# Norm beside the mask, maxima before the flags, the inversion in f16, and every low part of an expert on VectorE

**Profiler page.** The page is one execution under the profiler, slowest core; times in us unless marked ns, Lnnn a source line. Parts: engine busy times, 40 slices in busy tenths (PEclk is TensorE's granted clock), DMA queues, the critical chain, the costliest instruction groups (busy, mean ns, idle before and its releaser), DMA issues.

```text
span 579.1 us, 10447 instructions
## 1 busy us (share of the span) xinstructions
PE 536.2 (93%) x3003; PEld 307.3 (53%) x3004; DVE 436.3 (75%) x983; ACT 303.5 (52%) x514; POOL 212.3 (37%) x320
## 2 busy tenths in 40 slices
PE   7767999999999999999899999999999999999960
PEld 4746544444444443544464666666666666666630
DVE  2687879965887779879993678788778778878850
ACT  2570377964643465244493555555555555555530
POOL 3342313214243506210013255455455455545332
PEclk9879999999999999999999999999999999999995
DMA  7993204024001400150183145445445544544422
GB/s 248 364 397 132 75 19 149 1 99 139 1 1 55 164 1 0 47 209 1 45 312 117 55 80 90 87 75 88 91 72 86 94 74 79 88 87 75 70 37 36
DMA packets 32718, 57.02 MB, mean 98 GB/s; under 512 B 3624, under 2 KB 14120, under 8 KB 32688
## 3 DMA queue, kind: packets, MB, share of 16 engines
q0 software_dynamic: 8736, 20.45, 20.5%
q1 hardware_dynamic: 22368, 35.41, 17.3%
q10 hardware_dynamic: 1584, 0.79, 0.5%
HBM read 37.77 MB, written 18.87 MB: 98 GB/s over the span
## 4 chain that ended last, share of the span: by engine, by line
PE 52%; DVE 22%; ACT 8%; issue 6%; DMA 5%; SPq 2%; POOL 1%; DVEq 0%; POOLq 0%; ACTq 0%
PE ps L1532 24%; PE ps L1550 12%; PE ps L1425 7%; ACT w_sb L634 3%; PE ps L1437 3%; DVE junk L847 3%; DVE arena L1018 2%; PE ps L1541 2%; PE ps L1449 2%; DMA out<-room,ridx 2%; DVE room L872 2%; DMA w_sb<-in_L_ffn_sw 2%; DMA arena<-in_x 2%; DVE w_sb L998 2%; SPq L337 1%
## 5 line engine op out<-in xcount | busy, mean ns | idle before, releaser
L1532 PE MATMUL ps<-w_sb,room 128*128 x936 | 146.1, 312 | 2.6 <-DVE room L1180 2.6
L1532 PEld LDWEIGHTS ps<-w_sb,room 128*128 128x128 f16 x936 | 91.1, 98 | 56.5 <-issue 3.7
L1175 DVE SCALAR_TENSOR_TENSOR sw_sb<-arena,scl,sw_sb 128x1536 f16<-128x1536 f16 x39 | 71.0, 1820 | 47.8 <-ACT sw_sb L748 47.8
L546 POOL DMA_INDIRECT out<-room,ridx x39 | 63.9, 1638 | 96.7 <-issue 78.1
L1425 PE MATMUL ps<-sw_sb,arena 128*128 128x512 f32 x192 | 91.2, 610 | 5.0 <-DVE arena L1018 5.0
L748 ACT ACTIVATE sw_sb<-arena,scl 128x1536 f16 x39 | 61.4, 1575 | 45.0 <-PE ps L1550 42.2
L1550 PE MATMUL ps<-sw_sb,room 128*128 128x512 f16 (+1 forms) x351 | 82.2, 379 | 1.3 <-DVE room L1169 1.3
L1410 PE MATMUL ps<-arena 128*128 128x512 f16 x352 | 79.9, 379 | 0.2 <-DVE arena L1018 0.2
L1425 PEld LDWEIGHTS ps<-sw_sb,arena 128*128 128x128 f32 x192 | 33.0, 189 | 53.5 <-issue 43.8
L533 POOL DMA_INDIRECT room<-z_rows,gidx x39 | 40.9, 1048 | 41.6 <-POOL gidx L527 29.0
L1410 PEld LDWEIGHTS ps<-arena 128*128 128x128 f16 x352 | 33.9, 98 | 40.6 <-DVE arena L1018 1.2
(11 more groups left out here) (214 smaller groups left out, 816.6 us busy)
## 6 DMA issues: line engine op xcount, KB each, us to landing
w_sb<-in_L_ffn_w SPq DMA_DIRECT2D x16, 704.0 KB, 7.2
arena<-in_L_ffn_w SPq DMA_DIRECT2D x7, 768.0 KB, 7.5
out<-arena SPq DMA_DIRECT2D x17, 256.0 KB, 2.1
arena<-in_x SPq DMA_DIRECT2D x16, 256.0 KB, 5.5
z_rows<-room SPq DMA_DIRECT2D x4, 1024.0 KB, 5.6
w_sb<-in_L_ffn_sw SPq DMA_DIRECT2D x2, 1280.0 KB, 9.2
sw_sb<-in_L_ffn_sw SPq DMA_DIRECT2D x1, 1280.0 KB, 11.2
room<-in_ctx ACTq DMA_DIRECT2D x3, 256.0 KB, 3.3
```

Source lines behind the costliest of these rows:

```text
L546: gp.indirect_dma_start(out=out[:], out_offset=bass.IndirectOffsetOnAxis(ap=ridx[par][:], axis=0), in_=ysb[par], in_offset=None, compute_o ...
L1175: dve.scalar_tensor_tensor(w2hl[par][:, 1], w2_v[:, bass.ds(e, 1), :, :].rearrange("p a c n -> p (a c) n"), scl[:, 2, 0:1], w2hl[par][:, 0 ...
L1532: ins = pe.matmul(bank(EH + 2 * par + a)[:, 0:FI], zgT[par][:, hz, k, :], w13_v[:, bass.ds(e + E * a, 1), k, hw, :].rearrange("p a i -> p ...
```

**Timings so far.**

| | before |
|---|---|
| median of 3 runs | 581.62 us (580.97 to 584.64) |
| profiled execution | 580.86 us, span 579.1 us, mean granted clock 0.979 |
| TensorE busy (weight load) | 536.2 us, 93% (307.3 us) |
| VectorE busy | 436.3 us, 75% |
| ScalarE busy | 303.5 us, 52% |
| GpSimd busy | 212.3 us, 37% |
| TensorE busy from 260 to 300 us | 38.1 of 40 us |
| granted TensorE clock from 0 to 50 us | 0.90 |

**Task.**

```python
# for each of 4 batches of 512 rows x 512
sim = jnp.einsum('bhnd,bhmd->bnm', Q, K) / (jnp.sqrt(d) * H)      # from ctx_512
threshold = jax.lax.top_k(sim, int(n * 0.3))[0][:, :, -1:]        # the 153rd largest of 512
A = jax.nn.sigmoid(sim) * (sim >= threshold)
x = x + (1.0 - gamma) * _layernorm(x) + gamma * (A + swapaxes(A, -1, -2)) * 0.5

z = _layernorm(x)                                                  # 2048 tokens x 512
scores = softmax(z @ gate_w.T)                                     # 8 experts
topk_w, topk_idx = jax.lax.top_k(scores, 2); topk_w /= topk_w.sum(-1)
y = sum over the two of topk_w * (silu(z @ w1[e]) * (z @ w3[e])) @ w2[e]      # 352 wide
shared = silu(z @ sw1) * (z @ sw3) @ sw2                                      # 704 wide
out = x + y + shared
```

**Change tried.** The sum and the root for the shared weights move from the moves of batch 0 to either side of its mask. Two tiles of the picked entries are made by VectorE in one operation and counted by ScalarE; GpSimd multiplies only the other two. The maxima come before the flags, and in the periods the flags come one step later. The inversion works in f16, with four words (token and three parts of the weight) instead of two f32 words. VectorE makes the low part of all sixteen halves of experts. In the last step the first gathered rows are turned one chunk earlier, and the total for w2 is taken inside the first step of the loop.

```diff
-        qoh = in_room(0, INV_BUFS * P).rearrange("p (i q) -> p i q", i=INV_BUFS)
-        joh = in_room(INV_BUFS * P, INV_BUFS * 2 * ET).rearrange("p (i a j) -> p i a j", i=INV_BUFS, a=2)
+        qoh = in_room(0, INV_BUFS * P).bitcast(F16)[:, 0:INV_BUFS * P].rearrange("p (i q) -> p i q", i=INV_BUFS)
+        joh = in_room(INV_BUFS * P, INV_BUFS * 2 * ET).bitcast(F16).rearrange("p (i a j) -> p i a j", i=INV_BUFS, a=WORDS)
...
-        LAST_CUT, Z_CUT = 3, 3
+        ROWS_CUT, LAST_CUT, Z_CUT = 2, 4, 3
+        PUT_POOL, PUT_DVE = (2, 3), (0, 1)
-        POOL_JOIN, POOL_Z = {2: 1, 3: 6}, {2: 2, 3: 7}
+        POOL_JOIN, POOL_Z = {}, {}
-        HIGH_AT = {(1, 2): 0, (1, 4): 1, (1, 5): 2, (2, 0): 4, (2, 2): 5, (2, 4): 6, (2, 5): 7}
-        LOW_AT = {(1, 3): 0, (2, 0): 4, (2, 3): 5}
+        HIGH_AT = {(1, 2): 0, (1, 3): 1, (1, 4): 2, (2, 0): 4, (2, 2): 5, (2, 3): 6, (2, 4): 7}
+        LOW_AT = {(1, 3): 0, (1, 4): 1, (1, 8): 2, (2, 0): 4, (2, 3): 5, (2, 4): 6, (2, 8): 7}
...
 # GpSimd
-                for t in range(NT):
-                    gp.wait_ge(sm("under_end"), NT * b + t + 1)
+                for n, t in enumerate(PUT_POOL):
+                    gp.wait_ge(sm("under_end"), len(PUT_POOL) * b + n + 1)
                     gp.tensor_tensor(A[:, t, :], A[:, t, :], S[:, t, :], ALU.mult).then_inc(sm("entries_put"), 1)
...
-                    if b == 0:
-                        norm(0)
...
                         put_entries(b)
                         sigmoid(b)
+                        if b == 0:
+                            norm(0)
...
 # ScalarE
+            def count_under(b):
+                act.wait_ge(sm("moved"), b + 1)
+                for n, t in enumerate(PUT_DVE):
+                    act.wait_ge(sm("counted"), counted(b, MOVES - 1) + n)
+                    act.activation(bank(2 + n), S[:, t, :], ACT.Sign, bias=tD[:, t:t + 1], scale=-1.0,
+                                   accum_out=cnt[:, t:t + 1]).then_inc(sm("counted"), 1)
...
+            count_under(0)
             keep_ctx(1)
-            high_shared()
             keep_g(1)
             tanh(0)
+            high_shared()
...
+                        if s == 3:
+                            count_under(b + 1)
...
 # VectorE
             def pick(b):
...
-                for t in range(NT):
-
+                for t in PUT_POOL:
                     dve.tensor_scalar(A[:, t, :], S[:, t, :], tD[:, t:t + 1], None, ALU.is_lt, ALU.add,
                                       accum_out=cnt[:, t:t + 1]).then_inc(sm("under_end"), 1)
+                for t in PUT_DVE:
+                    dve.scalar_tensor_tensor(A[:, t, :], S[:, t, :], tD[:, t:t + 1], S[:, t, :], ALU.is_lt, ALU.mult).then_inc(sm("product_put"), 1)
...
 # the routing
-                    link(dve.tensor_copy(pair[:, s, 0, :], tok1[:]))
-                    link(dve.tensor_copy(pair[:, s, 1, :], r16[:, W0 + s, :]))
+                    follow(dve.tensor_copy(pair[:, s, 0, :], tok1[:]))
+                rest = r16[:, 8:8 + SLOTS, :]
+                link(dve.tensor_scalar(rest, r16[:, W0:W0 + SLOTS, :], 4096.0, None, ALU.mult))
+                for part in range(1, WORDS):
+                    link(dve.tensor_copy(pair[:, :, part, :], rest))
+                    if part + 1 < WORDS:
+                        link(dve.tensor_tensor(rest, rest, pair[:, :, part, :], ALU.subtract))
...
-                dve.scalar_tensor_tensor(joh[:, c % INV_BUFS], iota_j.unsqueeze(1).broadcast_to([P, 2, ET]), r16[:, J0 + s, t:t + 1],
-                                         pair[:, s, :, t:t + 1].broadcast_to([P, 2, ET]), ALU.is_equal, ALU.mult).then_inc(sm("inv_made"), 1)
+                dve.scalar_tensor_tensor(joh[:, c % INV_BUFS], iota_j.unsqueeze(1).broadcast_to([P, WORDS, ET]), r16[:, J0 + s, t:t + 1],
+                                         pair[:, s, :, t:t + 1].broadcast_to([P, WORDS, ET]), ALU.is_equal, ALU.mult).then_inc(sm("inv_made"), 1)
...
 # VectorE, batch 0
-                if i == MOVES - 3:
-                    square_shared()
-                    sum_squares(0)
-                if i == MOVES - 2:
-                    keep_total(0)
-                if i == MOVES - 1:
-                    scale(0)
             pick(0)
-            flag_missed(0)
             for t in range(NT):
                 top(0, t)
+            flag_missed(0)
             pick_rank(0)
+            square_shared()
+            sum_squares(0)
             mask(0)
+            keep_total(0)
             add_a(0)
+            scale(0)
             join(0)
...
 # VectorE, the periods
+                        if s == 4:
+                            for t in range(NT):
+                                top(b + 1, t)
                         if (b, s) in LOW_AT:
                             low_expert(LOW_AT[b, s])
-                        if s == 4:
+                        if s == 5:
                             flag_missed(b + 1)
-                            for t in range(NT):
-                                top(b + 1, t)
-                        if s == 5:
                             pick_rank(b + 1)
...
 # TensorE
-                pe.matmul(bank(INV_T)[:, 0:2 * ET], qoh[:, c % INV_BUFS], joh[:, c % INV_BUFS].rearrange("p a j -> p (a j)"), start=(c == 0), stop=(c == SLOTS * TT - 1)).then_inc(sm("inv_used"), 1)
+                pe.matmul(bank(INV_T)[:, 0:WORDS * ET], qoh[:, c % INV_BUFS], joh[:, c % INV_BUFS].rearrange("p a j -> p (a j)"), start=(c == 0), stop=(c == SLOTS * TT - 1)).then_inc(sm("inv_used"), 1)
...
-            for n in range(1, NT + 1):
-                pe.wait_ge(sm("under_end"), n)
-                warm(6)
-            sum_missed(0)
             for n in range(1, NT + 1):
                 pe.wait_ge(sm("top_done"), n)
                 warm(6)
+            sum_missed(0)
+            pe.wait_ge(sm("masked"), 1)
+            total_squares(0, bank(7)[:, 0:1])
...
                         if s == 6 and b + 1 < B:
-                            shared_down(b, s - SC, range(3))
+                            shared_down(b, s - SC, range(4))
                             sum_missed(b + 1)
-                            shared_down(b, s - SC, range(3, SC))
+                            shared_down(b, s - SC, range(4, SC))
...
                         elif s == STEPS - 1 and b == B - 1:
-                            shared_down(b, s - SC, range(LAST_CUT))
+                            shared_down(b, s - SC, range(ROWS_CUT))
+                            turn_rows(0, 0)
+                            shared_down(b, s - SC, range(ROWS_CUT, LAST_CUT))
...
-                            turn_rows(0, 0)
-                            total_squares(2, bank(W2_JUNK)[:, 0:1])
```

More of the change, by code:

```diff
@@ L214, in build @@
         tables += ET
+        WORDS = 4
+        assert TT * P <= 2048
         assert INV_BUFS * (P + 2 * ET) <= 2 * NT * N
-        qoh = in_room(0, INV_BUFS * P).rearrange("p (i q) -> p i q", i=INV_BUFS)
-        joh = in_room(INV_BUFS * P, INV_BUFS * 2 * ET).rearrange("p (i a j) -> p i a j", i=INV_BUFS, a=2)
+        qoh = in_room(0, INV_BUFS * P).bitcast(F16)[:, 0:INV_BUFS * P].rearrange("p (i q) -> p i q", i=INV_BUFS)
+        joh = in_room(INV_BUFS * P, INV_BUFS * 2 * ET).bitcast(F16).rearrange("p (i a j) -> p i a j", i=INV_BUFS, a=WORDS)
         ridx = [sb(f"ridx{i}", [P, 1], I32) for i in range(2)]
@@ L223, in build @@
         tables += 2 * SLOTS * TT
-        pair = in_room(tables, SLOTS * 2 * TT).rearrange("p (s a t) -> p s a t", s=SLOTS, a=2)
+        pair = in_room(tables, SLOTS * 2 * TT).bitcast(F16).rearrange("p (s a t) -> p s a t", s=SLOTS, a=WORDS)
         tables += SLOTS * 2 * TT
@@ L263, in build @@
         NORM_DVE, NORM_ACT = (0, 1), (2, 3)
+        PUT_POOL, PUT_DVE = (2, 3), (0, 1)
+        assert PUT_DVE + PUT_POOL == tuple(range(NT))
         def split_tiles(b):
@@ L282, in squares_at @@
             return [g for g, place in enumerate(SQUARES) if place == (b, s)]
-        POOL_JOIN, POOL_Z = {2: 1, 3: 6}, {2: 2, 3: 7}
+        POOL_JOIN, POOL_Z = {}, {}
         POOLED = sorted([*POOL_JOIN.values(), *POOL_Z.values()])
-        HIGH_AT = {(1, 2): 0, (1, 4): 1, (1, 5): 2, (2, 0): 4, (2, 2): 5, (2, 4): 6, (2, 5): 7}
-        LOW_AT = {(1, 3): 0, (2, 0): 4, (2, 3): 5}
+        HIGH_AT = {(1, 2): 0, (1, 3): 1, (1, 4): 2, (2, 0): 4, (2, 2): 5, (2, 3): 6, (2, 4): 7}
+        LOW_AT = {(1, 3): 0, (1, 4): 1, (1, 8): 2, (2, 0): 4, (2, 3): 5, (2, 4): 6, (2, 8): 7}
         LAST_FIRST = 8
+        LAST_AT = {0: 9, 1: 10, 2: 11, 3: 12, 4: 13, 5: 14, 6: 15}
         def on_pool(g):
@@ L301, in counted @@
         def counted(b, i):
-            before = sum(len(split_tiles(c)[1]) for c in range(b)) * MOVES
+            before = sum(len(split_tiles(c)[1]) * MOVES + len(PUT_DVE) for c in range(b))
             return before + (i + 1) * len(split_tiles(b)[1])
@@ L625, in square_gate @@
             def square_gate():
```

(66 more changed lines are left out.)

**After the run.** Run time went up by 3.1%.

The kernel after the change took 602.23 us (median of 4 runs, 598.18 to 603.84), the kernel before 581.54 us (4 runs). The ratio is 1.0312, with a 95% interval of 1.0275 to 1.0348: slower by 3.1%, where 579.4 us had been forecast, in a range of 575.2 to 583.0.

A forecast was written before the change was run, and what follows sets the result against it. TensorE was taken to bound the middle and the expert loop, with VectorE's order often ending the wait elsewhere. Start -2.5, middle periods +1.8 and last period -1.5 summed to -2.2 us, so 579.4 us, range 575.2 to 583.0 us.

The forecast's parts named there:

- The start: Before and around the first mask: mask about 3 us earlier, 0.5 us of squares and 1 us of scaling back; together -2.5 us.
- The middle periods: Three middle periods: late flags keep TensorE some 2 us longer, partly absorbed; VectorE has idle time; +0.6 us each, +1.8 us.
- The last period: Last period with the inversion: earlier low part, f16 inversion and earlier turn of first rows, perhaps -1.5 us net.
- The saving on TensorE: Inversion in the last period: TensorE's about 8 us become about 2.3 in f16 (estimate); the 5.7 us not kept whole.
- VectorE ends each half: Inversion: VectorE finishes each half, with +3.4 us there from 32 double-width tables and the words.
- the earlier low part: Last period: the low part moved from GpSimd, which held ScalarE 4.1 us, is ready earlier on VectorE, about -2 us.
- The strongest other way: Late flags stall TensorE 2 us whole each period, wider tables delay first gather 2 us: 585 us; no separate chance given.

**Why the prediction was wrong.**

The kernel took 602.2 us where 579.4 had been forecast and the kernel before took 581.5. The main cause of the measured outcome: with the low parts on VectorE, two of ScalarE's high parts in each of two middle periods were set one step earlier, each ahead of a silu. Each has to wait for VectorE's low part of the expert before (5.2 and 4.8 us in the first of these periods), and the silu waits with it. So the sixth silu began at 167.5 us instead of 161.4, TensorE waited 3.2 us for the fifth hidden chunk and 2.5 us more for the flags, which now come behind the sixth, and ran at its lower clock after that. Putting these high parts one step later, with all low parts still on VectorE, brought the kernel's time, as a ratio to that of the kernel before, from 1.0312 to 1.0163. With the flags directly behind the maxima in addition it was 1.0080. With the flags moved alone it was 1.0268, which is not clear of the 1.0312.

- The start was forecast at -2.5 us, from the maxima before the flags and the norm's work taken out of the moves. Its terms (the mask 3 us earlier, 0.5 and 1 us coming back) add up to -1.5 us and not to -2.5. The direction was right and the size too small: the first mask began at 39.6 us instead of 44.6, the first turn of z at 55.9 instead of 59.5 us, -3.6 us (-1.6 to -3.9 us in the profiles of the six kernels that share this start).
- The middle periods were forecast at +0.6 us each, because the late flags cost 2 us of TensorE's wait, part of it absorbed, and because VectorE had idle time for two more low parts. This step failed: they cost +1.2, +11.4 and +8.9 us. The wait for the flags alone was sized about right (0.3, 2.5 and 3.1 us). What was missed is that a low part is also a permit for ScalarE: its duration of 1.7 us was counted, and its place in the other engine's order was not read. The changed table of high parts stood in the diff, and the wait of a high part for the low part before it in the code.
- The two products that `pick` makes on VectorE were counted for the start alone, and stood at nothing in the periods. In period 0, which has no low parts and no early high parts, TensorE's wait for the fifth hidden chunk, made directly behind `pick`, went from 0.45 to 2.04 us, and the period from 48.5 to 49.7. It was 2.04 us in all six kernels with the new `pick`, and 0.46 us in the kernel before with only its tables changed. No run took the new `pick` out by itself.
- The clock wasn't in the sum at all. After the two waits TensorE ran at 0.50 to 0.54 of full speed for 10 us, and twelve records of the down product took 10.5 us instead of 5.8. With TensorE's idle stretches filled by products that nobody reads, and no result ready earlier, the two periods were 6.3 us shorter. So about a third of their 20.4 us was the lower clock, two thirds the waits.
- The last period was forecast at -1.5 us: TensorE saving 5.7 us on the inversion, VectorE doing 3.4 us more, 2 us gained from an earlier low part. It cost 2.7 us. The saving on TensorE was smaller than the estimate (5.5 us of products and 2.2 us of waits between them, against 8.0 us in f32), since VectorE's tables paced it at 0.49 us for each product instead of 0.41. The forecast that VectorE ends each half was right. And the clock was lower here too, 0.85 on average from 300 to 335 us: 0.59 behind a wait of 2.2 us for the last hidden chunk, and 0.70 behind the row of short products with gaps of up to 0.25 us. With the old inversion in the kernel with high parts and flags put back, the ratio went from 1.0080 to 1.0052, which is not clear of the noise. The gain from the earlier low part was 0.9 us and not 2: with the tables alone changed in the kernel before, its last period took 77.3 us instead of 78.2, in one profile of each.
- The strongest other way was named as a stall of 2 us in each period and a gather 2 us late, 585 us. Its direction was right; it lacked both the wait between ScalarE and VectorE and the clock.

The early high parts do not explain the whole alone. In the kernel before, the same tables cost a ratio of 1.0113 only; there the second low part is made ahead of the maxima (ScalarE waits 2.5 us for it instead of 4.8) and the flags are early. Of the loss of 3.1%, 2.3 belong to the orders together: high part ahead of the silu and, with the maxima ahead of the low part, flags behind the last chunk; the place of the maxima was not changed by itself. Of the 0.8% that is left, the inversion and the new `pick` are the likely parts, and neither was isolated clear of the noise.

**What to carry to other kernels.**

When a piece of work moves to another engine, look for what its end permits and not only for what it costs: here the next high part, and through the order of ScalarE's program a silu that had nothing to do with experts. Where two engines permit each other's next step, each waits for everything that the other has in front of that step. And a wait of 3 us for TensorE is priced by the wait and by the slow stretch that may follow it; where a stall can't be avoided, products that nobody reads held the clock at 1.00.

**What the runs showed of the hardware.**

- Idle stretches of TensorE of 3.2 and 2.5 us, with 5 us of products between them, were followed by 10 us at 0.50 to 0.54 of the full clock. The length of a single idle stretch did not decide by itself: behind the same wait of 2.04 us in period 0 the eight records of the down product took 5.37 us with the flags alone put back, and 3.67 us in the five other kernels with the new `pick`. The shortest single wait with slow records behind it was 1.9 us (high parts alone put back, period 2, 5.40 us); behind one of 3.2 us they once took 3.70 us (flags alone put back, period 1).
- With high parts and flags put back, it also fell behind a stretch in which TensorE was never idle for longer than 0.25 us, but did single products of 156 columns with such a gap before each: sixteen records of the f32 product behind it took 10.0 us instead of 7.5.
- VectorE's operation with two inputs in SBUF, beside GpSimd's product of two tensors, took twice as long as one of the same 512 columns with one input. Timeline of VectorE at the start:

```profile
29.58 0.74 DVE L890 TENSOR_SCALAR_CACHE_REDUCE room<-room,tD 128x512 f32<-128x512 f32 x1
...
30.25 2.99 DVE L893 SCALAR_TENSOR_TENSOR room<-room,tD 128x512 f32<-128x512 f32 x2
```

Two tiles took 2.99 us there, so making them on VectorE cost 1.5 us more than the comparison that it replaced, while GpSimd (L476) multiplied its own tiles. The Trainium skill, in the Specifications of "GPSIMD Engine Reference", says that GpSimd's interfaces to SBUF are shared with VectorE and that they contend where a VectorE instruction has two inputs in SBUF; these rows fit it. The first mask is the same kind of operation, with two inputs in SBUF of the same size; it ran while GpSimd was idle (VectorE L958 from 39.6 us on) and took 2.73 us for four tiles, 0.68 each. No run here made the two products themselves without GpSimd's beside them.
